# The end of the experts: per-ring waits ahead of the loads of the two sums, and the last two GpSimd turns written out without gathers that nobody reads

## The diff under test

The GpSimd loop runs two sets of four turns fewer (`DRAIN = 2`; the count in `tile0` is made smaller by as much), and the last eight turns are written out behind it. Of these, turns 148 and 149 still gather, turns 150 to 155 don't, and the last four don't wait for a landing. SyncE's loads of the two sums no longer wait for `s_free` to have counted all turns. The loads of `ya_d` wait for the puts of real tiles in rings 0 and 2, those of `yb_d` for those in rings 1 and 3; the wait for `s_free` to count all turns now stands ahead of the last quarter of SyncE's stores.

```diff
+DRAIN = 2
...
-            turns = sp.value_load(tile0[0:1, GE + 1:GE + 2], min_val=GE // RING, max_val=MAXT // RING + 1) * RING
-            sp.wait_ge(s_free, turns + 5)
             for i in range(2):
+                for r in range(i, RING, 2):
+                    sp.wait_ge(s_put[r], sp.snap((total + (RING - 1 - r)) // RING + r // 2, min_val=1, max_val=MAXT // RING + 2) * 16)
                 for k, (t0, t1) in enumerate(OUT_TILES):
                     sp.dma_start(ysum[i][:, t0:t1, :], by_tile[i][:, t0:t1, :]).then_inc(s_y[k], 16)
+            steady = sp.value_load(tile0[0:1, GE + 1:GE + 2], min_val=GE // RING - DRAIN, max_val=MAXT // RING + 1)
             for k, (t0, t1) in enumerate(OUT_TILES):
+                if k == len(OUT_TILES) - 1:
+                    sp.wait_ge(s_free, steady * RING + (RING * DRAIN + 5))
                 sp.wait_ge(s_fin, k + 1)
...
-            with pool.Fori(0, count) as i:
-                for r in range(RING):
-                    g = i * RING + r
-
+            def turn(i, r, landing, another):
+                g = i * RING + r
+                if landing:
                     pool.wait_ge(s_get[r], (i + 2) * 16)
-                    pool.sem_inc(s_got, 1)
+                pool.sem_inc(s_got, 1)
+                if another:
                     pool.wait_ge(s_gidx, g + (LEAD - RING + 2))
                     pool.sem_inc(s_turn, 1)
                     get((r + LEAD) % RING)
-                    pool.wait_ge(s_put[(r - 2) % RING], (i + 1) * 16)
-                    pool.wait_ge(s_ev, g + 3)
-                    pool.sem_inc(s_free, 1)
-                    put(r)
+                pool.wait_ge(s_put[(r - 2) % RING], (i + 1) * 16)
+                pool.wait_ge(s_ev, g + 3)
+                pool.sem_inc(s_free, 1)
+                put(r)
+
+            with pool.Fori(0, steady) as i:
+                for r in range(RING):
+                    turn(i, r, True, True)
+            for k in range(DRAIN):
+                for r in range(RING):
+                    left = RING * (DRAIN - k) - r
+                    turn(steady + k, r, left > RING, left > LEAD)
             for r in range(RING - 2, RING):
-                pool.wait_ge(s_put[r], (count + 1) * 16)
+                pool.wait_ge(s_put[r], (steady + (DRAIN + 1)) * 16)
                 pool.sem_inc(s_free, 1)
-            for n in range(RING, LEAD):
-                pool.wait_ge(s_get[n % RING], (count + n // RING + 1) * 16)
-            pool.wait_ge(s_turn, count * RING)
+            pool.wait_ge(s_turn, steady * RING + (DRAIN * RING - LEAD))
```

More of the change, by code:

```diff
@@ L915, in _ @@
             nc.vector.tensor_copy(n_tile[:, :], counts)
-            link(nc.vector.tensor_scalar(tile0[:, GE + 1:GE + 2], starts[:, GE:GE + 1], float(RING - 1), None, ALU.add))
+            link(nc.vector.tensor_scalar(tile0[:, GE + 1:GE + 2], starts[:, GE:GE + 1], float(RING - 1 - RING * DRAIN), None, ALU.add))
             link(nc.vector.tensor_scalar(tile0[:, GE + 1:GE + 2], tile0[:, GE + 1:GE + 2], RING.bit_length() - 1, None,
@@ L1100, in _ @@
                 get(n % RING)
-            count = pool.value_load(tile0[0:1, GE + 1:GE + 2], min_val=GE // RING, max_val=MAXT // RING + 1)
-            with pool.Fori(0, count) as i:
-                for r in range(RING):
-                    g = i * RING + r
+            steady = pool.value_load(tile0[0:1, GE + 1:GE + 2], min_val=GE // RING - DRAIN, max_val=MAXT // RING + 1)
+            def turn(i, r, landing, another):
+                g = i * RING + r
+                if landing:
                     pool.wait_ge(s_get[r], (i + 2) * 16)
-                    pool.sem_inc(s_got, 1)
+                pool.sem_inc(s_got, 1)
+                if another:
                     pool.wait_ge(s_gidx, g + (LEAD - RING + 2))
```

## The computation

```python
glog = xf @ Wg + bg
ggates, gidx = _topk_gates(glog, KG)                       # KG = 2 of 4 groups
elog = jnp.einsum('nd,gde->nge', xf, We) + be
egates, eidx = _topk_gates(elog, KE)                       # KE = 4 of 8 experts
combine = gw[:, :, None] * ew
y = jnp.zeros_like(xf)
for g in range(G):
    h = jax.nn.gelu(jnp.einsum('nd,edm->enm', xf, W1[g]) + b1[g][:, None, :], approximate=False)
    o = jnp.einsum('enm,emd->end', h, W2[g]) + b2[g][:, None, :]
    y = y + jnp.einsum('end,ne->nd', o, combine[:, g, :])
...
h = h + _L0_ffn_ref(_layernorm(h, axis=-1), ...)
```

## Where the time went without the edit

| what | value |
|---|---|
| time, median of 3 runs | 1029.9 us (1029.11 to 1030.31) |
| the profiled execution's own time | 1030.86 us |
| its span | 1029.0 us |
| busy: PE, DVE, ACT, POOL | 898.2 us (87%), 706.1 us (69%), 629.9 us (61%), 510.1 us (50%) |
| last product of the second layer starts | 996.11 us |
| loads of `ya_d` and of `yb_d` start | 1011.84 us and 1014.02 us |
| first store of the result starts | 1021.58 us |

### Profiler output for the unedited kernel

How to read it: one execution, slowest core, us unless ns; L and a number is a source line. 1 busy time by engine, 2 the same in 40 slices (tenths; PEclk the granted TensorE clock), 3 DMA queues, 4 the chain that set the end, 5 groups by cost and what they waited for, 6 DMA issues and landing times.

```text
span 1029.0 us, 36700 instructions
## 1 busy us (share of the span) xinstructions
PE 898.2 (87%) x12455; PEld 829.4 (81%) x12456; DVE 706.1 (69%) x1796; ACT 629.9 (61%) x1408; POOL 510.1 (50%) x370
## 2 busy tenths in 40 slices
PE   3879999999897199599999999999999999999960
PEld 2667778878796088599998998999989898999960
DVE  1567777777665899667768667686577767766661
ACT  0466655665622110578778778787687868776760
POOL 3011111111100000368777888887888878777772
PEclk7979999999996555599999999999999999999995
DMA  9300000000031210776658556685486757644436
GB/s 240 82 2 2 0 0 0 0 0 0 6 94 69 87 66 2 222 198 133 156 117 213 120 113 170 131 211 115 64 197 140 174 111 179 161 63 66 68 63 217
DMA packets 55588, 104.20 MB, mean 101 GB/s; under 512 B 9652, under 2 KB 33791, under 8 KB 55172
## 3 DMA queue, kind: packets, MB, share of 16 engines
q0 software_dynamic: 30912, 37.57, 21.3%
q1 hardware_dynamic: 23428, 65.37, 20.8%
q10 hardware_dynamic: 1216, 0.84, 0.2%
HBM read 80.55 MB, written 23.20 MB: 101 GB/s over the span
## 4 chain that ended last, share of the span: by engine, by line
PE 53%; DMA 2%; issue 2%; DVE 1%; SPq 0%; POOL 0%; ACT 0%; DVEq 0%; POOLq 0%; ACTq 0%
PE hps L1144 28%; PE ops L1153 22%; PE xps L1128 3%; DMA ysum<-yb_d 1%; DMA raw_set<-in_W 1%; DMA xg<-xrow_d,get_at 1%; DMA yb_d<-part,put_at 0%; DVE ysum L1310 0%; POOL xg L1080 0%; SPq L1070 0%; SPq L543 0%; DVE w2l L1245 0%; ACT w2h L1189 0%; SPq L1038 0%; DVE w1lb L1245 0%
## 5 line engine op out<-in xcount | busy, mean ns | idle before, releaser
L1080 POOL DMA_INDIRECT xg<-xrow_d,get_at x162 | 188.8, 1165 | 163.8 <-DVE get_at L1283 104.6
L1144 PE MATMUL hps<-xT,w1h 128*128 x1836 | 257.3, 220 | 14.2 <-issue 11.9
L1257 DVE TENSOR_TENSOR hidl<-hid,hidh 128x384 f16<-128x384 f32 x306 | 170.5, 557 | 87.5 <-ACT hid L1199 86.0
L1153 PE MATMUL ops<-w2h,hidh 128*128 128x192 f16 x924 | 228.3, 247 | 0.9 <-DVE part L1265 0.9
L1153 PE MATMUL ops<-w2h,hidl 128*128 128x192 f16 x924 | 228.0, 247 | 0.0
L1153 PE MATMUL ops<-w2l,hidh 128*128 128x192 f16 x924 | 227.8, 247 | 0.0
L1144 PE MATMUL hps<-xT,w1lb 66*128 x918 | 204.9, 223 | 0.0
L1144 PE MATMUL hps<-xT,w1hr 128*128 x918 | 202.7, 221 | 0.0
L1144 PE MATMUL hps<-xT,w1l 128*128 x918 | 201.0, 219 | 0.0
L1198 ACT ACTIVATE hidh<-hps 128x384 f16<-128x384 f32 x306 | 150.5, 492 | 73.5 <-PE ops L1153 69.9
L1144 PEld LDWEIGHTS hps<-xT,w1h 128*128 128x128 f16 x1836 | 152.5, 99 | 23.6 <-issue 22.1
(11 more groups left out here) (210 smaller groups left out, 1883.1 us busy)
## 6 DMA issues: line engine op xcount, KB each, us to landing
raw_set<-in_W SPq DMA_DIRECT2D x25, 576.0 KB, 5.0
raw_set<-in_W SPq DMA_DIRECT2D x25, 384.0 KB, 4.0
raw1r_set<-in_W SPq DMA_DIRECT2D x50, 192.0 KB
raw<-in_W SPq DMA_DIRECT2D x9, 576.0 KB
arena<-in_xpT SPq DMA_DIRECT2D x9, 384.0 KB, 22.7
raw<-in_W SPq DMA_DIRECT2D x9, 384.0 KB
raw1r<-in_W SPq DMA_DIRECT2D x18, 192.0 KB
xg<-xrow_d,get_at POOLq DMA_INDIRECT x162
```

The costliest lines, as they stand in the source:

```text
L1080: pool.indirect_dma_start(xg[:, XROW * r:XROW * r + XROW], None, d["xrow"][:, :], bass.IndirectOffsetOnAxis(ap=get_at[:, r:r + 1], axis=0) ...
L1144: mm = nc.tensor.matmul(o, w, x, start=(k == 0), stop=(k == len(terms) - 1))
L1153: mm = nc.tensor.matmul(ops[:, 0:D], a[i][:, col], w[q][:, wcol], start=(i == 0 and c == 0 and a is hidh and w is w2h), stop=(i == 1 and c ...
L1257: nc.vector.tensor_tensor(hidl[i][:, :], hid[i][:, :], hidh[i][:, :], ALU.subtract).then_inc(s_hl[i], 1)
```

## Measured

The kernel now needs 0.79% less time.

The changed kernel takes 1021.61 us (median of six runs, 1016.99 to 1025.96) against 1030.53 us for the kernel before in the same comparison (six runs, 1029.11 to 1032.17). The ratio is 0.9921, 95% interval 0.9895 to 0.9947: faster by 0.8%. The profiled execution took 1020.85 us, its span is 1019.0 us (1030.86 and 1029.0 us before).

What follows compares the result with a forecast made beforehand. The prediction took GpSimd's chain of filler turns, ahead of SyncE's first load, to set the kernel's end: 1029.9 - 9.6 (earlier first load) + 1.6 (filler puts under the loads) = 1021.9 us, range 1019.6 to 1024.6.

Steps and rivals of the forecast that it cites:

- The start of the first load: End of the kernel: SyncE's first load starts at about 1002.2 us against 1011.84, 9.6 us earlier.
- The stores' new wait for all turns: At SyncE's stores at the end: the wait ends near 1009 us and binds nobody.
- The fillers under the loads: Loads before the additions: about two filler puts, 0.8 us each, meet them and give 1.6 us back.
- The dropped gathers: GpSimd's last turns: six gathers dropped free GpSimd, but until then the matmuls set the pace; worth nothing.
- The way to the other side: Kernel's end: fetching new GpSimd code and filler packets hold last puts and loads by 12 us, ending at 1032; slower 0.02.

## Review

### Why the prediction was right

The prediction was 1021.9 us, from 1029.9 - 9.6 + 1.6; 1021.6 us were measured, against 1030.5 us for the kernel before in the same comparison. The forecast gain of 8.0 us is what the end of the kernel shows, 8.1 us. That the two times meet within 0.3 us is luck: single executions of the changed kernel lay between 1017.0 and 1026.0 us, and the medians differ by 8.9 us.

The main cause of the gain is the wait ahead of the loads of the two sums. Before, it ended only when three filler turns (three gathers that nobody reads and three puts into padding rows) had run through behind the last real put: 14.10 us from the end of the last real part to the first load. After, it ends when that put has landed, 4.44 us behind the part. With SyncE's new waits alone, and GpSimd's loop as before, this stretch was 4.67 us, and the kernel took 1024.0 us against 1031.6 us beside it. So the wait alone gives 9.4 of the 9.7 us of the stretch.

**The start of the first load: right.** It was put together from the lag between a part's end and its put's start where GpSimd is free, 0.8 us (0.77 measured), and the put's landing, 3.6 us (3.52). That gave 9.6 us gained, and 9.66 came. The stores' new wait for all turns was judged to bind nobody, and it did not: the last filler's put started at 1002.94 us, 7.3 us ahead of the first addition.

**The fillers under the loads: the right mechanism and size, the count of puts partly luck.** The step was that about two filler puts of 0.8 us of all engines each would delay the loads by 1.6 us. Between the profiles of before and after, the stretch from first load to first addition grew by 1.43 us. Taking the filler puts out of the changed kernel shortened it from 9.98 to 7.97 us, so they cost 2.0 us there. All three puts lay in the stretch, not two: their queue moved 0.30 MB and took 23.3% of the engines' 9.98 us, 2.3 us, 0.8 us a put. But 0.72 us of this fell into the first microsecond, in which none of the loads' packets was on the engines yet. Only 17.8% of the other 8.98 us, 1.6 us, stood beside the loads. The prediction did not have this microsecond; its smaller count of puts made up for it. The 0.4 us between 1.6 and 2.0 us go with the loads themselves: of them 2.71 MB had passed before the first addition, and 2.56 MB without filler puts.

The difference between 1.4 and 2.0 us is the kernel before: its loads took 8.55 us with no put beside them, 0.5 us more than the 8.03 us with all loads behind the last filler and the gathers gone, and the 7.97 us without filler puts. At the same pace, 320 to 323 GB/s, 2.75 MB had passed there before the first addition, and 2.56 MB in the other two. Why the engines took more of the later loads' packets first is open.

The Trainium skill, "DMA: Bandwidth & Descriptors", section "Queues, rings and completion order", says that each DMA engine takes turns between the queues that have work, a packet at a time. The trace agrees as far as it goes: packets of both queues lie in the same stretch, with 77.6% and 23.3% of the engines' time; the order of single packets is not in these rows. A put that nobody waits for is not free where others' transfers fill the engines: here the three cost 2.0 us.

**The dropped gathers: "nothing" was nearly right.** The prediction gave them no value, since the matmuls set the pace ahead of the last part. No gain shows there: from the first gather of the experts to the last real part it took 579.4 us before and 579.5 us with SyncE's new waits alone, and 580.0 to 580.8 us in four profiles with the written-out turns. That is 0.5 to 1.4 us the other way, and whether the new code or scatter makes it is open. Behind the last part the dropped gathers are worth 1.0 us, which the prediction did not have. With SyncE's new waits alone the end took 24.18 us, against 23.14 us with the whole change: the first load starts 0.2 us later behind the part, and from there to the end of the span it takes 19.51 us and not 18.70. The likely reason for the latter is fewer packets beside the loads: GpSimd's queue had 566 packets in the first 13.3 us of the loads there, and 432 with the whole change. Where the loads still waited for all turns, dropping the gathers gave 3.9 us, and the kernel took 1027.1 us. That gain and the wait's are two ways to the same idle time and don't add up: 7.1 and 3.9 us alone, 8.1 us together.

**The way to the other side: not seen.** New straight-line code for GpSimd was feared to hold the last real puts and, with small filler packets between the loads, to cost 12 us. The last real put started 0.77 us behind its part from the written-out turns and 0.91 us from the loop, and the packets cost the 2.0 us above.

**Not counted as the change's:** the profiled spans differ by 10.0 us, of which 8.1 us lie behind the last part. The 1.9 us ahead of it are an expert stage that began 3.2 us earlier (415.2 against 418.4) and took 1.3 us longer. They had the other sign, 0.9 us slower, in a second profile of the same changed kernel, whose expert stage began at 418.0 us and not at 415.2. The medians of whole kernels carry this scatter too.

### What to carry to other kernels

Where a loop is rounded up to whole turns, ask of each wait behind it whether it counts the real work or the padding: here the padding was on the end's path with 9.7 us. What is taken off the path still uses the DMA engines; find what it will run beside, and charge it by its share of the engines in the time in which the other's packets are really there, which gave 1.6 us where 1.4 to 2.0 were found. To judge a change at the end of a long kernel, divide the profiles at the last event ahead of it: the whole spans differed by 10.0 us, the tails by 8.1.

### What the runs showed of the hardware that was not expected

- A scattering add is far dearer to the DMA engines, byte for byte, than a plain load. In the 9.98 us from the first load to the first addition of the changed kernel the puts' queue took 23.3% for 0.30 MB, 7.8 us per MB, and the loads 77.6% for 2.71 MB, 2.9 us per MB. Its packets are small, 0.7 KB on average against 3.1 KB; no run tells the price of the adding from that of the small packets.
- The engines take up a load late: SyncE's first load started at 999.57 us in the kernel without filler puts, and in the next microsecond one packet of its queue was on the engines, 1.3% of their time; from then to the first addition they were 99.6% busy with the loads.
- The stages ahead of the experts differ by 2.8 us between two executions of one program, 415.21 against 418.00 us at the first gather, and the granted clock of TensorE with them, 0.918 and 0.910. In another pair the lag can be seen to begin: with SyncE's new waits alone and with GpSimd's new turns alone VectorE's timelines agree within 0.02 us up to 303.5 us. From 300 to 310 us the mean granted clock was 0.83 in the one and 1.00 in the other (1.00 is 2.4 GHz, 0.50 is 1.2 GHz), and by 329 us the first was 2.6 us behind.
- From the first gather to the end of the first part it took 16.1 us in both profiles with the old GpSimd loop, and 17.2, 17.2, 17.3 and 16.4 us in the four with the new one (the changed kernel, GpSimd's new turns alone, the changed kernel once more, and without filler puts). In the changed kernel that is 1.1 of the 1.3 us by which its expert stage was longer. Loads of weights use the DMA engines there (75.2% of their time in the kernel before, 77.6% in the changed one), and ScalarE waits for one to land, 0.18 us in the kernel before, 0.69 and 0.92 us in the two profiles of the changed one. Whether the new code has a hand in this or the executions scatter is open; no run isolates it.
